# The second half's exponential written to SBUF, and the DT product moved to 32-row tiles

### Which function is being tuned?

```python
e = emb_table[x]; h = einsum('bse,de->bsd', e, proj_w)        # (64, 256, 256)
xn = layernorm(layernorm(h)); x_main, z = split(xn @ W_in.T)
x_conv = silu(causal_conv4(x_main) + conv_b)
A = -exp(A_log); dt = softplus(x_conv @ W_dt.T + b_dt)         # dt: (64, 256, 256)
Bm = x_conv @ W_B.T; Cm = x_conv @ W_C.T                      # 64 states
def step(h, inp):                                              # 256 steps, one after the other
    A_bar = exp(A * dt_t[..., None])
    h = A_bar * h + xc_t[..., None] * B_t[:, None, :]
    y_t = einsum('bdn,bn->bd', h, C_t) + xc_t * Dp
    return h, y_t
# then y * silu(z), W_out and the residual; layernorm; a gelu FFN 256 -> 1024 -> 256
# with a product of token rows added to its weights; the residual
```

### Which lines change?

The exponential of the second half is written to the ring ER in SBUF in every slot, and VectorE reads it there. The bank of DT is then free when that exponential is done. The rows of dt are held in another layout: instead of one 96-row block for 16 steps with a selector per step (128 rows, with zeros), the 6 rows of each step and half stand in a 32-row tile, with one selector of 6 rows; the tile is one of the two that U of the same half unit doesn't use. DTR is now single and no longer doubled by unit parity, so its loads wait for the DT products of the unit before. In a half slot the DT products are issued ahead of Y. All tables of slots and lists of leads are new.

```diff
-PE_Y = [-3, -3, -1, -3, -3, -1, -4, -2, 0, -1, -3, -1, -1, -1, -1, -2, -6, -4, -5, -3, -1, -5, -5, -3, -1, -2, -4,
-        -2, -5, -4, -4, -2]
-
-ACT_A0 = [4, 3, 4, 3, 4, 5, 5, 5, 3, 4, 4, 4, 4, 4, 4, 4, 2, 3, 4, 4, 5, 3, 2, 3, 4, 4, 4, 4, 5, 4, 5, 5]
-
-ACT_A1 = [1, 2, 2, 2, 3, 3, 3, 3, 2, 3, 2, 3, 2, 2, 3, 1, 1, 2, 2, 3, 3, 0, 1, 2, 3, 3, 3, 1, 3, 2, 4, 2]
-
-EVICTED = []
+PE_DT0 = [6, 6, 7, 7, 6, 5, 6, 7, 7, 7, 7, 7, 6, 6, 8, 7, 8, 6, 7, 6, 7, 7, 7, 7, 6, 7, 7, 7, 8, 7, 7, 7]
+
+PE_DT1 = [4, 4, 5, 3, 3, 4, 4, 4, 5, 5, 5, 5, 5, 4, 6, 5, 5, 5, 4, 5, 5, 5, 4, 4, 5, 5, 5, 5, 4, 5, 5, 5]
+
+PE_Y = [-3, -3, -1, -2, 0, 0, 0, 0, 0, -3, -2, -4, -2, -2, 0, -1, -4, -2, -5, -3, -1, -6, -5, -3, -1, 0, 0, -5, -6,
+        -4, -3, -2]
+
+ACT_A0 = [5, 3, 5, 4, 2, 1, 2, 3, 5, 6, 5, 5, 5, 5, 4, 2, 2, 3, 3, 4, 4, 5, 4, 4, 5, 2, 3, 2, 3, 5, 4, 4]
+
+ACT_A1 = [1, 2, 2, 2, 0, 0, 1, 2, 4, 4, 2, 2, 3, 1, 3, 0, 1, 1, 2, 1, 2, 2, 2, 3, 3, 0, 1, 1, 2, 3, 2, 3]
+
+EVICTED = list(range(TU))
 
 EARLIEST = -16
...
@@ -171,7 +171,7 @@
         HALF = sb("HALF", [128, NB])
         OWN = sb("OWN", [128, NB])
         MASKQ = sb("MASKQ", [128, TOK])
-        SEL = sb("SEL", [128, Q, 128], BF16)
+        SEL = sb("SEL", [128, 128], BF16)
         ONES = sb("ONES", [128, 128])
         NHALF = sb("NHALF", [128, T2])
 
...
@@ -208,7 +208,7 @@
         LS = sb("LS", [128, PH, Q, NB * N], BF16)
         CT = sb("CT", [128, 2, T2, S, Q])
         CS = sb("CS", [128, 2, QT, G, NB * Q])
-        DTR = sb("DTR", [128, 2, T2, G, D], BF16)
+        DTR = sb("DTR", [128, PH, Q, D], BF16)
         AR = sb("AR", [128, A_RING, PH * D])
         ER = sb("ER", [128, E_RING, PH * D])
         HR = sb("HR", [128, H_RING, HALVES, PH * D])
...
@@ -412,6 +416,15 @@
         def row_tile(h, e):
 
             return 32 * (HALVES * h + e)
+
+        def dt_tile(h, e):
+
+            return row_tile(T2 - 1 - h, e)
+
+        def decay_source(par, h, e, b):
+
+            x = xs[par, NPROD:NPROD + PARTS, h].rearrange("r (g b q) d -> b r g q d", b=NB, q=Q)[b]
+            return x[:, PH * e:PH * (e + 1)].rearrange("r g q d -> r g (q d)")
 
         def by_token(ap):
 
...
@@ -482,18 +495,15 @@
                 def load(n, first=False):
                     par = n % 2
                     sp.wait_ge(dts_written[par][h], dts_count(n))
-                    if first:
-                        sp.wait_ge(zeroed_dve, 1)
-                    elif n > 1:
+                    if not first:
 
                         for e in range(HALVES):
-                            sp.wait_ge(dt_ready[e], (n - 1) * TU - 1)
-                    for i in range(PARTS):
-                        x = xs[par, NPROD + i, h].rearrange("(g b q) d -> b q g d", b=NB, q=Q)
+                            sp.wait_ge(dt_ready[e], (n - 1) * TU + (h + 1) * Q - 1)
+                    for e in range(HALVES):
                         for b in range(NB):
-                            row = PARTS * b + i
-                            sp.dma_start(DTR[row:row + NB * PARTS * (Q - 1) + 1:NB * PARTS, par, h],
-                                         x[b]).then_inc(decay_rows[par][h], 16)
+                            row = dt_tile(h, e) + PARTS * b
+                            sp.dma_start(DTR[row:row + PARTS].rearrange("r g q d -> r g (q d)"),
+                                         decay_source(par, h, e, b)).then_inc(decay_rows[h], 16)
                 return load
 
             def load_rows(h):
...
@@ -983,13 +993,11 @@
                     write_first_dt(1, MID, "act", "mid_dt")
                     write_first_dt(2, LO, "pool", "lo_dt")
             act.wait_ge(dts_written[0][0], dts_count(0))
-            act.wait_ge(zeroed_dve, 1)
-            for i in range(PARTS):
-                x = xs[0, NPROD + i, 0].rearrange("(g b q) d -> b q g d", b=NB, q=Q)
+            for e in range(HALVES):
                 for b in range(NB):
-                    row = PARTS * b + i
-                    act.dma_start(DTR[row:row + NB * PARTS * (Q - 1) + 1:NB * PARTS, 0, 0],
-                                  x[b]).then_inc(decay_rows[0][0], 16)
+                    row = dt_tile(0, e) + PARTS * b
+                    act.dma_start(DTR[row:row + PARTS].rearrange("r g q d -> r g (q d)"),
+                                  decay_source(0, 0, e, b)).then_inc(decay_rows[0], 16)
 
             f(ACOL[:, 1:2], ACOL[:, 0:1], ACT.Exp).then_inc(decay_ready, 1)
             act.wait_ge(decay_ready, 1)
...
@@ -1477,14 +1484,16 @@
                 h, q = divmod(t, Q)
                 if e == 0:
                     if q == 0 or T == 1:
-                        pe.wait_ge(decay_rows[n % 2][h], (n // 2 + 1) * (16 * NB * PARTS))
+                        pe.wait_ge(decay_rows[h], decay_count(n))
                     if T > len(DT) and evicted(T - len(DT)):
                         pe.wait_ge(a_ready[1], T - len(DT))
                     elif T > len(DT):
                         pe.wait_ge(v_done, T - len(DT))
                 else:
                     pe.wait_ge(a_ready[0], T)
-                mm(dt_bank(T)[:, :], SEL[:, q, :], DTR[:, n % 2, h, PH * e:PH * (e + 1)], start=True, stop=True
+                row = dt_tile(h, e)
+                rows = slice(row, row + NB * PARTS)
+                mm(dt_bank(T)[:, :], SEL[rows, :], DTR[rows, :, q, :], start=True, stop=True, tile_position=(row, 0)
                    ).then_inc(dt_ready[e], 1)
 
             def scan_y(m, t):
...
@@ -1512,12 +1521,12 @@
 
             def scan_products(now):
 
-                for T in due(PE_Y, now):
-                    scan_y(*divmod(T, TU))
                 for T in due(PE_DT1, now):
                     scan_dt(T, 1)
                 for T in due(PE_DT0, now):
                     scan_dt(T, 0)
+                for T in due(PE_Y, now):
+                    scan_y(*divmod(T, TU))
 
             for n, table in ((0, EARLY), (0, LATE), (1, EARLY)):
                 if table is LATE:
...
@@ -1598,11 +1607,11 @@
     idx = arr(idx.reshape(CORES, 128, UNITS * T2))
 
 
-    sel = np.zeros((128, Q, 128), ml_dtypes.bfloat16)
-    for q in range(Q):
+    sel = np.zeros((128, 128), ml_dtypes.bfloat16)
+    for base in range(0, 128, 32):
         for b in range(NB):
-            row = PARTS * (NB * q + b)
-            sel[row:row + PARTS, q, N * b:N * b + N] = 1
+            row = base + PARTS * b
+            sel[row:row + PARTS, N * b:N * b + N] = 1
     half = np.repeat(np.eye(NB, dtype=np.float32), N, axis=0)
     own = np.tile(np.repeat(np.eye(NB, dtype=np.float32), Q, axis=0), (G, 1))
```

More of the change, by code:

```diff
@@ L73 @@
 }
[L81 to L104, removed]
@@ L105 @@
-PE_HALF = {"yT": 23, "wo": 24, "hnT": 28, "s": 29}
-LORA_SLOT = 12
-PE_DT0 = [6, 5, 5, 6, 6, 6, 6, 6, 6, 6, 6, 6, 6, 6, 6, 6, 6, 6, 5, 6, 6, 5, 6, 6, 6, 6, 6, 7, 6, 6, 6, 6]
-PE_DT1 = [5, 4, 4, 4, 4, 4, 4, 4, 4, 4, 4, 4, 4, 4, 4, 4, 4, 4, 4, 4, 4, 4, 4, 4, 4, 4, 5, 5, 5, 4, 4, 4]
-PE_Y = [-3, -3, -1, -3, -3, -1, -4, -2, 0, -1, -3, -1, -1, -1, -1, -2, -6, -4, -5, -3, -1, -5, -5, -3, -1, -2, -4,
-        -2, -5, -4, -4, -2]
-ACT_A0 = [4, 3, 4, 3, 4, 5, 5, 5, 3, 4, 4, 4, 4, 4, 4, 4, 2, 3, 4, 4, 5, 3, 2, 3, 4, 4, 4, 4, 5, 4, 5, 5]
@@ L118 @@
-ACT_A1 = [1, 2, 2, 2, 3, 3, 3, 3, 2, 3, 2, 3, 2, 2, 3, 1, 1, 2, 2, 3, 3, 0, 1, 2, 3, 3, 3, 1, 3, 2, 4, 2]
-EVICTED = []
+SP_LATE = {"hi": 14, "mid": 18, "lo": 20, "hi_dt": 21, "mid_dt": 23, "lo_dt": 23, "rows0": 24, "decay0": 24,
+           "decay1": 24}
+SP_NEXT = {"rows1": 2}
+POOL_EARLY = {"gather": 0, "rs1": 25, "hres0": 26, "hres1": 27, "rs2": 28}
+POOL_LATE = {"w": 13, "r1_xb0": 15, "r1_xb1": 16, "cl0": 17, "cl1": 17, "lo_xb0": 18, "lo_xb1": 19, "r1_dt": 20,
+             "lo_dt": 22}
+POOL_BACK = {"rs": 10, "permute": 12}
@@ new lines @@
+POOL_FILL = {"cs1": 4, "cs2": 12, "cs3": 23, "cs0": 31}
+POOL_HALF = {"rs": 25}
+ACT_EARLY = {"embT": 19, "h0": 25}
+ACT_LATE = {"xnT": 0, "xm": 6, "cv0": 7, "silu": 9, "dtx": 9, "na": 10, "e": 11, "bc": 13, "xt": 14, "hi_xb": 15,
+            "ln": 16, "mid_xb": 17, "hi_dt": 19, "mid_dt": 21}
+ACT_BACK = {"store": 5, "yT": 5, "hnT": 16, "hid0": 17, "hid1": 18, "hid2": 18, "hid3": 19, "hid4": 20, "hid5": 20,
+            "hid6": 22, "hid7": 24, "gelu": 26}
+ACT_HALF = {"yT": 21, "hnT": 28}
+DVE_EARLY = {"st1": 24, "xa": 25, "st2": 26, "xn": 29}
@@ new lines @@
+DVE_LATE = {"carry": 0, "cv1": 8, "cv2": 8, "cv3": 8, "wl": 16, "dt": 18}
+DVE_BACK = {"gate": 1, "h1": 9, "hn": 11, "columns": 15, "sm": 16, "qm": 27, "out": 31}
+DVE_HALF = {"gate": 17, "h1": 24, "hn": 26, "sm": 31}
+PE_EARLY = {"embT": 14, "h0": 23, "xnT": 31}
+PE_LATE = {"xm0": 0, "xm1": 3, "z0": 8, "z1": 8, "dt0": 8, "dt1": 8, "bt": 9, "bc": 9, "xt": 12}
+PE_BACK = {"yT": 3, "wo0": 7, "wo1": 8, "hnT": 11, "s": 15, "hid0": 16, "hid1": 16, "hid2": 17, "hid3": 17,
+           "hid4": 18, "hid5": 19, "hid6": 21, "hid7": 22, "q": 25, "out1a": 25, "out1b": 26, "out1c": 26,
+           "out1d": 27, "out0a": 28, "out0b": 28, "out0c": 29, "out0d": 30}
@@ new lines @@
```

(19 more changed lines are left out.)

### What did one profiled run look like?

The page is one execution under the profiler, slowest core; times in us unless marked ns, Lnnn a source line. Parts: engine busy times, 40 slices in busy tenths (PEclk is TensorE's granted clock), DMA queues, the critical chain, the costliest instruction groups (busy, mean ns, idle before and its releaser), DMA issues. The chain is left out here.

```text
span 772.4 us, 15507 instructions; the slowest of 8 cores (768.0 to 772.4 us)
## 1 busy us (share of the span) xinstructions
PE 685.2 (89%) x5138; PEld 371.2 (48%) x5138; DVE 612.8 (79%) x1323; ACT 502.0 (65%) x833; POOL 493.2 (64%) x682
## 2 busy tenths in 40 slices
PE   1618888997999999999999999999999998889998
PEld 0513422353554554555555464555455464435477
DVE  2147897898779987999889987998889986987741
ACT  1335864585766877577857877587847876646732
POOL 3166596757757586758867586757856784655520
PEclk9967976799999999999999999999999999979999
DMA  6254135301243025411343035301442124300000
GB/s 150 92 129 77 24 91 83 58 1 35 79 72 64 1 62 99 61 25 32 92 68 55 6 95 80 52 15 32 109 61 41 32 76 74 60 2 1 1 14 14
DMA packets 62335, 42.83 MB, mean 55 GB/s; under 512 B 25904, under 2 KB 57888, under 8 KB 60920
## 3 DMA queue, kind: packets, MB, share of 16 engines
q1 hardware_dynamic: 58528, 36.54, 25.0%
q10 hardware_dynamic: 3216, 4.79, 2.0%
q0 software_dynamic: 512, 0.53, 0.4%
HBM read 22.37 MB, written 19.40 MB: 54 GB/s over the span
## 5 line engine op out<-in xcount | busy, mean ns | idle before, releaser
L711 POOL TENSOR_TENSOR V<-AR,HR 128x256 f32<-128x256 f32 x510 | 376.2, 742 | 207.4 <-DVE HR L1200 144.5
L1200 DVE TENSOR_TENSOR HR<-V,U 128x256 f32<-128x256 f32 x512 | 213.1, 416 | 71.5 <-PE U L1467 45.5
L773 ACT ACTIVATE DT<-DT,ACOL 128x512 f32<-128x512 f32 x255 | 169.2, 664 | 126.1 <-PE DT L1487 124.0
L773 ACT ACTIVATE AR<-DT,ACOL 128x512 f32<-128x512 f32 x255 | 174.9, 686 | 43.0 <-PE DT L1487 42.4
L1487 PE MATMUL DT<-DTR,SEL 128*128 128x512 bf16 x510 | 177.2, 403 | 23.0 <-DVE V L1208 15.3
L1208 DVE TENSOR_TENSOR V<-DT,HR 128x512 f32<-128x512 f32 x255 | 174.6, 685 | 18.1 <-ACT DT L773 16.3
L1215 DVE TENSOR_TENSOR HR<-V,U 128x512 f32<-128x512 f32 x256 | 174.2, 680 | 0.2
L1507 PE MATMUL Y<-HR,CS 128*32 128x256 f32 x2048 | 149.6, 400 | 0.0
L1467 PE MATMUL U<-RM,LS 18*128 18x256 bf16 x1024 | 103.7, 281 | 17.1 <-DVE HR L1200 14.7
L1487 PEld LDWEIGHTS DT<-DTR,SEL 128*128 128x128 bf16 x510 | 42.1, 97 | 122.3 <-issue 44.3
L1467 PEld LDWEIGHTS U<-RM,LS 18*128 18x128 bf16 x1024 | 29.3, 93 | 119.4 <-DVE HR L1200 72.3
(11 more groups left out here) (143 smaller groups left out, 753.6 us busy)
## 6 DMA issues: line engine op xcount, KB each, us to landing
RM<-rows_x SPq DMA_DIRECT2D x60, 144.0 KB
LS<-rows_b SPq DMA_DIRECT2D x60, 72.0 KB
rows_x<-HI SPq DMA_DIRECT2D x16, 192.0 KB, 2.4
rows_x<-MID SPq DMA_DIRECT2D x16, 192.0 KB, 2.4
rows_x<-LO SPq DMA_DIRECT2D x16, 192.0 KB, 2.4
DTR<-rows_x SPq DMA_DIRECT2D x90, 32.0 KB, 6.0
W<-in_w ACTq DMA_DIRECT2D x2, 1024.0 KB, 8.4
rows_b<-HI SPq DMA_DIRECT2D x16, 96.0 KB, 2.5
```

Source lines behind the costliest of these rows:

```text
L711: tt(V[:, 0, cols], AR[:, T % A_RING, cols], HR[:, (t - 1) % H_RING, 0, cols], ALU.mult).then_inc(v_pool_done, 1)
L773: return nc.scalar.activation(dst, src, func, **kw)
L1200: tt(HR[:, T % H_RING, 0, cols], V[:, 0, cols], u_bank(T, 0)[:, cols], ALU.add).then_inc(h_pool_done if g == 0 else h_done, 1)
```

### What were the times without the change?

| | before |
|---|---|
| time, median of 3 | 778.74 us (775.15 to 848.47) |
| the profiled execution, its time | 774.27 us |
| its span on the slowest core | 772.4 us |
| PE / DVE / ACT / POOL busy, share of the span | 89% / 79% / 65% / 64% |
| DT product on PE, busy (510 instructions) | 177.2 us |
| U product on PE, busy (1024 instructions) | 103.7 us |
| Y product on PE, busy (2048 instructions) | 149.6 us |
| POOL, V<-AR,HR, busy (510 instructions) | 376.2 us |
| DVE, V<-DT,HR, busy (255 instructions) | 174.6 us |

### What did the forecast say?

TensorE was taken to bound the 2.64 us step; relieved to about 2.2 us, with VectorE and GpSimd slowed to near 2.5 us, a step takes 2.58 us, so 15 us off 779 us: 764 us, range 735 to 794.

### Faster or slower?

Run time went up by 3.0%.

The changed kernel is slower: it takes 1.030 times the time of before, 95% interval 1.023 to 1.037. The medians are 811.02 us and 777.42 us; two of the four executions behind the first, in which one die ran at a lower clock, and one of 848.47 us behind the second are left out of the ratio, and the other two of the changed kernel took 798.33 and 801.13 us.

A forecast was written before the change was run, and what follows sets the result against it.

The forecast's parts named there:

- TensorE sets the pace, at 2.47 us of 2.64 us in each step: Mid-kernel time step of 2.64 us: TensorE busy 93%, or 2.47 us, ahead of VectorE's 2.30 and GpSimd's 1.85 us.
- DT beside U hides a good third of 0.77 us, so TensorE falls to about 2.2 us of a step: Two 387 ns DT products per step, on other array rows than U, partly overlap U; TensorE falls to about 2.2 us.
- The wait of DT for VectorE's product, 9.6 us from 220 to 640 us, goes: On TensorE mid-kernel, the 9.6 us that DT waits for VectorE's second-half product disappears.
- The product is held 0.2 us on average, and GpSimd takes 0.44 us more of a step: Both operands in SBUF: VectorE's second-half product is held some 0.2 us; GpSimd rises from 1.85 to about 2.3 us a step.
- Two engines stand near 2.5 us, and with imperfect packing a step takes 2.58 us: Two engines near 2.5 us, imperfect packing allowed for: 2.58 us a step, 0.06 us less in each of 256 steps.
- The strongest way to the other side: Nearly every second-half product meets GpSimd, held 0.42 us; VectorE at 2.72 us, kernel near 800 us; slower by over 2%: 0.25.

### Why was the prediction wrong?

The forecast was 764 us (735 to 794), most likely faster; the kernel became 3.0% slower (1.023 to 1.037), at 798 and 801 us.

The main cause is made of two costs. First and larger, VectorE's second-half product now reads both operands from SBUF while GpSimd reads SBUF, and the two hold each other up. With the exponential written to the ring in SBUF and read there as the only edit, the kernel took 2.1% more at an unchanged clock; with the ring written but the product reading PSUM again, 0.0% more (0.997 to 1.003). Second, the DT product of 6 rows lowers the granted clock of TensorE. With the old product of 128 rows put back into the changed kernel, the time at 1.2 GHz within the scan fell from 215 to 57 us per core (69 before) and the slowdown from 3.0% to 1.4%. With 32 rows in place of 6, the other 26 zeros, and nothing else changed, it fell to 165 us and the slowdown to 1.8%. The new tables and order gave back about 0.7% (1.021 with the ring on the old tables, 1.014 on the new ones).

The slowest core makes the second cost look larger than it is on most cores. By the median of the eight cores' spans (the median core) the steps are 16 us up for the ring (770.8 to 786.9 us), 7 us down for the new tables (780.0 us) and 9 us up for the 6 rows (788.9 us). The parts don't simply add: put alone into the kernel before, on its old tables, the 6-row product cost 5.7% with Y ahead of DT and about 10% with DT ahead.

Step by step:

- *TensorE sets the pace, at 2.47 us of 2.64 us in each step.* The busy shares were read rightly, but they hold at the clock of before (0.94), which the forecast took as given. And TensorE's share alone does not set the pace: with the ring as the only edit, TensorE was busy for less of 420 us in the middle (389.3 us, 403.4 before) and the kernel was slower.
- *DT beside U hides a good third of 0.77 us, so TensorE falls to about 2.2 us of a step.* This is the step that failed: the effect of six rows on the clock was put at nothing without a reason. The overlap is there, and larger than forecast: the time in which a DT or a U product runs fell from 265.9 to 180.1 us, 0.34 us in each of 255 steps, and two DT and four U products took 0.51 us together where with the old product they took 1.03 us. But TensorE did not fall to 2.2 us. On a core that shows the two levels alone it was busy for 388.8 us in 154 steps, 2.52 us each, from 220 to 640 us, where before it was for 403.4 us in 159, 2.54 us each. One Y product takes 634 ns at 1.2 GHz and 387 ns at 2.4 GHz, the Y products together cost 188.3 us for 149.6 on the slowest core, and a W_out product at the low clock took 2.07 us for 1.13. VectorE waited for U about as long as before, 23.4 us for 21.1. None of the ways to the other side that the forecast named was this one.
- *The wait of DT for VectorE's product, 9.6 us from 220 to 640 us, goes.* It did; DT then waited for the exponential instead, 5.6 us.
- *The product is held 0.2 us on average, and GpSimd takes 0.44 us more of a step.* The mechanism was right and the size too large: the product's mean rose by 0.08 us (685 to 764 ns) and GpSimd's two by 0.22 us together (742 to 852 ns each). About a quarter of the products, 66 of 255 on core 5, took over 720 ns. Yet with the ring as the only edit such small numbers cost 16 us: there 0.10 us more on VectorE and 0.20 us more on GpSimd come to 26 us and 51 us over the scan, and VectorE and GpSimd follow each other in each step. The forecast weighed them as busy time of single engines, against a TensorE that it took to be relieved.
- *Two engines stand near 2.5 us, and with imperfect packing a step takes 2.58 us.* By the forecast's own terms only VectorE stood there (2.30 + 0.20 us); GpSimd was at 2.29 us. The 0.08 us for packing came from no row. The step took 2.73 us (420 us in 154).
- *The strongest way to the other side was that nearly every product is held 0.42 us, and a kernel near 800 us.* The time came out there by chance, not by that way: three quarters of the products were hardly held, contention alone ended at 792 us on the old tables and 787 us on the new ones, and the product of six rows brought the rest.

The Trainium skill, SBUF — State Buffer, section "Who interferes with whom", states that a VectorE instruction with two SBUF inputs contends with a GpSimd instruction that reads SBUF, that one with at most one SBUF input, outside the modes that take both ports, doesn't, and that the order of issue decides who blocks. The runs agree in all three: 785 ns with two SBUF operands, 685 ns with one in PSUM, and whichever began second was held (VectorE 1.13 us when it began 0.14 us behind GpSimd, GpSimd 1.24 us when it began 0.04 us behind VectorE).

### What carries over to other kernels?

Before an operand of VectorE is moved from PSUM to SBUF to free a bank early, look at what GpSimd does in the same step: two engines that follow each other through SBUF pay on both sides, here 2.1% of the kernel. And a matmul that is made smaller to run beside another saves time at a fixed clock only: look at the stretches in which nothing else runs on TensorE, and at the granted clock behind them, since the large products that follow pay for it (2.07 us for 1.13 us here). Filling the product up with rows of zeros, 32 for 6, gave back most of what it had cost here. Read the clock records core by core as well: a mean of 0.85 can mix two levels with a third that only some cores show. When a change has two parts, run each alone; here each part alone was a loss, and the tables that were made for both hid some of it.

### What did the runs show of the hardware?

The granted clock goes with the rows that a product uses, and not only with its columns. With the same schedule, columns and overlap, the time at 1.2 GHz within the scan, mean of the cores, was 215 us with 6 rows and 165 us with 32 rows, of which 26 multiply by zero, though TensorE was busy for less with 32 (380.3 us of 420 at a granted clock of 0.94, for 388.8 us at 0.88); with 128 rows in one block (the DT products then run after U and not beside it) it was 57 us. In one stretch before the clock fell, the profile of the 6-row kernel had TensorE busy for 2.63 of 3.50 us; at the same place with 128 rows it was busy for 3.38 of 3.70 us and the clock stayed. How much of the last step, from 32 to 128 rows, is due to rows and how much to this larger occupation is open; no run here held one of them fixed.

The Trainium skill, TensorE: Matmul & The Clock Gate, section "What's actually happening", says that the low clock is the default and that activity releases it. The runs show both levels, 1.2 and 2.4 GHz, and add that a busy engine can still fall to the lower one: in the kernel with the 6-row product TensorE is busy for 90% of the ten stretches from 100 to 700 us (541.58 of 600 us on core 2) and the scan of that core has 217 us at 1.2 GHz. Two cores of one die also show a level of 0.81 for 128 and 121 us, at which one Y product takes 442 ns; what brought it is open.
